# A transformer layer with top-2 experts on 8 cores: token rows stored in token order and gathered by token numbers

### What does this kernel compute?

```python
h = layernorm(x) * (1 + ca) + sa
x = x + ga * attention(h, wq, wk, wv, wo)          # 16 query heads, 8 key/value heads
h = layernorm(x) * (1 + cb) + sb                   # 2048 channels
logits = h @ router_w + router_b                   # 8 experts
topk_vals, topk_idx = top_k(logits, 2)
topk_w = softmax(topk_vals)
expert_out = silu(einsum('td,edf->etf', h, expert_w) + expert_b[:, None, :])
combined = einsum('etf,te->tf', expert_out, full_w) # the two chosen experts of each token
y = h + combined @ proj_w + proj_b
x = x + gb * norm_w * y / rms(y)
```

### What was edited?

The normalised rows of a tile are stored as they are, in token order, to a DRAM tensor `us` of 4 MB, by SyncE. `xs`, the zeros and the scatter are gone. For each of the 8192 places (64 blocks of 128) the kernel computes which token stands there: `place` splits a place into block and row, makes a one-hot row for the place's row (`rsel`) and one for its block (`asel`), the latter times the token's number in its tile and times the number of the tile's first token; TensorE multiplies them and adds up all 8 tiles in one PSUM bank (128 x 64). Places that hold no token get 0. The first blocks' token numbers are every eighth column; the further blocks' are picked by comparing and summing. All 23 blocks are gathered from `us` by GpSimd. `h2` is laid out by tile, with the tiles shifted by two places, so that `stg` overlaps tiles 0 to 5 of it and not tiles 6 and 7; a spill is one 4 KB run per partition. The first eight expert weights are loaded ahead of the gathers. The clearing of `ebc` and `oneh` moves from VectorE to GpSimd.

```diff
-    xs = nc.dram_tensor("xs", [E * T, D], BF16, kind="Internal")
+    us = nc.dram_tensor("us", [T, D], BF16, kind="Internal")
...
-    jrow = at("jrow", [128, NOV], F32, 82 * KB + 512)
-    cring = at("cring", [1, NCH, NOV], F32, 83 * KB)
-    zero = at("zero", [128, D], BF16, 168 * KB)
+    jrow = at("jrow", [128, NOV], F32, 82 * KB + 480)
+    iota = at("iota", [128, 128], F32, 82 * KB + 544)
+    cring = at("cring", [1, NCH, NOV], F32, 83 * KB + 32)
+    rsel = at("rsel", [128, 2, 2, 128], BF16, 80 * KB)
+    asel = at("asel", [128, 2, 2, 2, 64], BF16, 84 * KB)
-    h2 = at("h2", [128, DC, T], BF16, 152 * KB)
+    h2 = at("h2", [128, 8, DC, 128], BF16, 152 * KB)
...
+    pick = at("pick", [128, NOV, 64], F32, 56 * KB)
...
-    posi = nc.alloc_sbuf_tensor("posi", [128, 8, 2], U32)
+    posi = nc.alloc_sbuf_tensor("posi", [128, 2], I32)
+    ari = nc.alloc_sbuf_tensor("ari", [128, 2, 2], I32)
+    arf = nc.alloc_sbuf_tensor("arf", [128, 2, 2], F32)
+    idf = nc.alloc_sbuf_tensor("idf", [128, 64], F32)
-    gidx = nc.alloc_sbuf_tensor("gidx", [128, NOV], U32)
+    gidx = nc.alloc_sbuf_tensor("gidx", [128, NBK], U32)
...
@@ -246,6 +252,9 @@
 
     def h2_back(tc):
         return h2r[tc // 6][:, tc % 6, :, :]
+
+    def h2_tile(tc):
+        return h2[:, (tc + 2) % 8, :, :]
 
     def u_tile(tc):
         return u_rings[tc % 4 // 2][:, tc % 2, :]
...
@@ -446,12 +457,6 @@
                     elif part == 0:
                         sp.wait_ge(s_av, 64 * gg)
                     load_group(gg + 1, 2 * part, 2 * part + 2, s_kv[(gg + 1) % 2])
-                    if gg >= 5 and part == 3:
-
-                        sp.wait_ge(s_con, 1)
-                        for e in range(4 * (gg - 5), 4 * (gg - 4)):
-                            sp.dma_start(out=bass.AP(xs, e * T * D, [[D, 128], [128 * D, 8], [1, D]]),
-                                         in_=zero[:, :].unsqueeze(1).to_broadcast([128, 8, D])).then_inc(s_z, 16)
 
             sp.wait_ge(s_md, 4)
             sp.wait_ge(s_s3, 1)
...
@@ -469,10 +474,17 @@
                              in_=bass.AP(xb, tc * 128 * D, [[D, 128], [1, D]])).then_inc(s_x[tc], 16)
             def spill_h2(tc):
                 sp.wait_ge(s_h2, 4 * (tc + 1))
-                sp.dma_start(out=bass.AP(h2s, tc * 128 * D, [[D, 128], [128, DC], [1, 128]]),
-                             in_=h2[:, :, tc * 128:(tc + 1) * 128]).then_inc(s_hs, 16)
+                sp.dma_start(out=bass.AP(h2s, tc * 128 * D, [[D, 128], [1, D]]),
+                             in_=h2_tile(tc).rearrange("p c t -> p (c t)")).then_inc(s_hs[tc // 6], 16)
+
+            def store_rows(tc):
+                sp.wait_ge(s_u2, tc + 1)
+                sp.dma_start(out=bass.AP(us, tc * 128 * D, [[D, 128], [1, D]]),
+                             in_=u_tile(tc)).then_inc(s_us[tc % 4], 16)
 
             for tc in range(8):
+                if tc > 0:
+                    store_rows(tc - 1)
                 sp.wait_ge(s_x2, 4 * (tc + 1))
                 sp.dma_start(out=bass.AP(x2s, tc * 128 * D, [[D, 128], [1, D]]),
                              in_=x2[:, tc % 2, :]).then_inc(s_xs[tc % 2], 16)
...
@@ -482,24 +494,13 @@
                                              [[D, 128], [1, D]])).then_inc(s_x[tc % 3], 16)
                 if tc >= 2:
                     spill_h2(tc - 2)
+            store_rows(7)
             for r in range(2):
                 sp.dma_start(out=ebf[8 * r:8 * r + 8, :], in_=expert_b[:, :]).then_inc(s_ebl, 16)
             spill_h2(6)
             spill_h2(7)
             for i in range(2):
                 sp.wait_ge(s_xs[i], 64)
-
-            sp.wait_ge(s_lg, 8)
-            sp.wait_ge(s_hs, 128)
-            for i in range(4):
-                sp.wait_ge(s_sc[i], 64)
-            for b in range(E):
-                if b >= 4:
-                    sp.wait_ge(s_gf[b % 4], 16)
-                if b >= NSTG:
-                    sp.wait_ge(s_gq, 4 * (b - NSTG + 1))
-                sp.dma_start(out=stg[:, b % NSTG, :],
-                             in_=bass.AP(xs, b * T * D, [[D, 128], [1, D]])).then_inc(s_gf[b % 4], 16)
 
             for m in range(NCH // 2 * NGR):
                 n, lo = m // NGR, m % NGR * 4
...
@@ -636,9 +636,6 @@
                     n, e = (w - RING) // E, (w - RING) % E
                     g.wait_ge(s_em, NBK * n + e + 1)
                     g.wait_ge(s_cp, NOV * (n + 1))
-                elif w == 0:
-                    g.wait_ge(s_x2, 32)
-                    g.wait_ge(s_cv, 16 * (NCV + 8))
                 elif w == 15:
                     g.wait_ge(s_gq, 4 * NBK)
                 if w % 4 == 0:
...
@@ -647,35 +644,37 @@
                     src = bass.AP(expert_w, w * 128 * DC * EC, [[DC * EC, 128], [1, DC * EC]])
                 g.dma_start(out=wr[:, s * DC * EC:(s + 1) * DC * EC], in_=src).then_inc(s_we[w % NWE], 16)
 
-            def load_further(j):
-                b = E + j
-                g.wait_ge(s_gq, 4 * (b - NSTG + 1))
-                g.indirect_dma_start(out=stg[:, b % NSTG, :], out_offset=None, in_=xs[:, :],
-                                     in_offset=bass.IndirectOffsetOnAxis(ap=gidx[:, j:j + 1], axis=0),
+            def load_rows(b):
+                if b >= NSTG:
+                    g.wait_ge(s_gq, 4 * (b - NSTG + 1))
+                g.indirect_dma_start(out=stg[:, b % NSTG, :], out_offset=None, in_=us[:, :],
+                                     in_offset=bass.IndirectOffsetOnAxis(ap=gidx[:, b:b + 1], axis=0),
                                      ).then_inc(s_gl[b % NSTG], 16)
 
 
-            g.wait_ge(s_z, 128)
-            for tc in range(8):
-                if tc == 6:
-                    for w in range(3):
-                        load_weights(w)
-                g.wait_ge(s_pos, tc + 1)
-                for i in range(2):
-                    g.indirect_dma_start(out=xs[:, :],
-                                         out_offset=bass.IndirectOffsetOnAxis(ap=posi[:, tc, i:i + 1], axis=0),
-                                         in_=u_tile(tc), in_offset=None).then_inc(s_sc[tc % 4], 16)
+            g.wait_ge(s_cv, 16 * (NCV + 8))
+            g.wait_ge(s_x2, 24)
+            for w in (3, 4):
+                load_weights(w)
+            g.wait_ge(s_x2, 32)
+            for w in (0, 1, 2, 5, 6, 7):
+                load_weights(w)
+            g.memset(ebc[:, :], 0.0).then_inc(s_ebz, 1)
+            g.wait_ge(s_u2, 8)
+            g.memset(oneh[:, :, :], 0.0).then_inc(s_ebz, 1)
 
             for i in range(4):
-                g.wait_ge(s_sc[i], 64)
-            g.wait_ge(s_hs, 128)
+                g.wait_ge(s_us[i], 32)
+            g.wait_ge(s_hs[0], 96)
             g.wait_ge(s_gi, 1)
-            g.wait_ge(s_gf[3], 16)
-            for w in range(3, 14):
+            for b in range(E):
+                load_rows(b)
+            g.wait_ge(s_hs[1], 32)
+            g.wait_ge(s_gi, 2)
+            for w in range(8, 14):
                 load_weights(w)
-                if w >= 8:
-                    for j in range(3 * (w - 8), min(NOV, 3 * (w - 7))):
-                        load_further(j)
+                for b in range(E + 3 * (w - 8), min(NBK, E + 3 * (w - 7))):
+                    load_rows(b)
             for w in range(14, NCH * E):
                 load_weights(w)
...
@@ -819,8 +818,9 @@
                 pe.wait_ge(s_h2, 4 * (n + 1))
                 if n > 0:
                     pe.wait_ge(s_mk, n)
+                    pe.wait_ge(s_pr, n)
                 for dc in range(DC):
-                    ins = pe.matmul(P[2][:, 8 * n:8 * n + 8], h2[:, dc, n * 128:(n + 1) * 128], rwb[:, dc, :],
+                    ins = pe.matmul(P[2][:, 8 * n:8 * n + 8], h2_tile(n)[:, dc, :], rwb[:, dc, :],
                                     start=(dc == 0), stop=(dc == DC - 1))
                 ins.then_inc(s_lg, 1)
...
@@ -828,19 +828,25 @@
 
                 pe.wait_ge(s_mk, n + 1)
                 if n > 0:
-                    pe.wait_ge(s_pos, n)
-                col = P[3][:, 8 * n:8 * n + 8]
+                    pe.wait_ge(s_pr, n)
+                col = P[2][:, 64 + 8 * n:64 + 8 * n + 8]
                 ins = pe.matmul(col, before[:, :], mkb[:, n, :], start=True, stop=(n == 0))
                 if n > 0:
                     ins = pe.matmul(col, ones_bf[:, :], cumb[:, n - 1, :], start=False, stop=True)
                 ins.then_inc(s_rk, 1)
 
+            def row_ids(n):
+
+                pe.wait_ge(s_ro, n + 1)
+                for i in range(2):
+                    for part in range(2):
+                        ins = pe.matmul(P[3][:, 0:64], rsel[:, n % 2, i, :], asel[:, n % 2, i, part, :],
+                                        start=(n == 0 and i == 0 and part == 0),
+                                        stop=(n == 7 and i == 1 and part == 1))
+                ins.then_inc(s_id, 1)
+
             def turn_block(b):
-                if b < E:
-                    pe.wait_ge(s_gf[b % 4], 16 * (b // 4 + 1))
-                else:
-
```

(90 more changed lines are left out.)

### What does the profiler show before the change?

The page is one execution under the profiler, slowest core; times in us unless marked ns, Lnnn a source line. Parts: engine busy times, 40 slices in busy tenths (PEclk is TensorE's granted clock), DMA queues, the critical chain, the costliest instruction groups (busy, mean ns, idle before and its releaser), DMA issues.

```text
span 2119.2 us, 46753 instructions; the slowest of 8 cores (2088.9 to 2119.2 us)
## 1 busy us (share of the span) xinstructions
PE 1789.8 (84%) x17614; PEld 1204.4 (57%) x17813; DVE 930.0 (44%) x1713; ACT 954.3 (45%) x1554; POOL 196.9 (9%) x381
## 2 busy tenths in 40 slices
PE   1388999999998999999999889935679887886896
PEld 0244454444545666666666554424679887876443
DVE  3156321444324556555522216776734343332465
ACT  0123131222217998988998872327612222221232
POOL 1010100000000000000000000112111111110120
PEclk9999999999999999999999999965899999998898
DMA  9999934776538799898699983669598999986654
GB/s 190 174 202 230 204 78 99 175 159 126 115 78 238 216 225 235 233 227 227 223 300 345 110 144 121 210 198 244 135 189 171 202 185 193 183 164 223 242 179 159
DMA packets 143419, 400.16 MB, mean 189 GB/s; under 512 B 31312, under 2 KB 71248, under 8 KB 124368
## 3 DMA queue, kind: packets, MB, share of 16 engines
q0 software_dynamic: 44416, 158.91, 42.1%
q1 hardware_dynamic: 92000, 204.42, 31.6%
q10 hardware_dynamic: 6784, 33.82, 4.1%
HBM read 422.56 MB, written 117.19 MB: 255 GB/s over the span
## 4 chain that ended last, share of the span: by engine, by line
PE 70%; DMA 17%; DVE 5%; issue 5%; ACT 3%; POOL 1%; DVEq 0%; ACTq 0%; SPq 0%; POOLq 0%
PE ps L862 11%; PE p L789 10%; PE ps L901 10%; PE ps L779 10%; PE ps L904 8%; DMA eo<-eos 8%; PE p L754 5%; PE ps L1008 4%; DMA wm_bf<-wmod 3%; PE ps L1059 3%; PE p L1059 3%; DMA wv<-wv_t 2%; PE p L702 1%; PE p L716 1%; DMA xin<-xb 1%
## 5 line engine op out<-in xcount | busy, mean ns | idle before, releaser
L1556 ACT ACTIVATE pt<-ps,bias_g 128x1024 bf16<-128x1024 f32 x512 | 552.8, 1113 | 61.5 <-PE ps L779 57.8
L789 PEld LDWEIGHTS p<-vg,pt 128*128 128x128 bf16 x4096 | 273.1, 98 | 138.6 <-issue 33.0
L789 PE MATMUL p<-vg,pt 128*128 128x129 bf16 x4096 | 319.1, 221 | 11.6 <-DVE avs L1145 5.5
L779 PE MATMUL ps<-qu,kg 128*128 128x512 bf16 x917 | 283.3, 381 | 21.3 <-issue 9.2
L862 PE MATMUL ps<-wc,xt 128*128 128x128 bf16 x3840 | 247.6, 226 | 59.7 <-ACT eos L1612 39.7
L1438 DVE COPY wc<-wr 128x2048 bf16 x240 | 163.6, 694 | 262.2 <-PE ps L865 237.4
L862 PEld LDWEIGHTS ps<-wc,xt 128*128 128x128 bf16 x3840 | 238.8, 102 | 66.1 <-issue 65.9
L1612 ACT ACTIVATE eos<-ps 128x128 bf16<-128x128 f32 x368 | 98.3, 279 | 336.3 <-PE ps L865 252.4
L901 PE MATMUL ps<-hring,wk 128*128 128x512 bf16 x713 | 174.8, 385 | 3.6 <-ACT kst L1530 2.0
L904 PE MATMUL ps<-wv,hring 128*128 128x512 bf16 x749 | 170.2, 379 | 3.0 <-ACT vst L1537 1.4
L754 PE MATMUL p<-hown,wq 128*128 128x512 bf16 x507 | 163.0, 379 | 2.3 <-DVE qmx L1120 2.0
(11 more groups left out here) (246 smaller groups left out, 1954.9 us busy)
## 6 DMA issues: line engine op xcount, KB each, us to landing
wmf<-wmod SPq DMA_DIRECT2D x64, 1024.0 KB, 7.3
wr<-expert_w POOLq DMA_DIRECT2D x96, 512.0 KB, 15.1
xin<-xb SPq DMA_DIRECT2D x32, 1024.0 KB, 11.5
xs<-zero SPq DMA_DIRECT2D x8, 4096.0 KB, 36.6
wm_bf<-wmod POOLq DMA_DIRECT2D x32, 512.0 KB, 14.0
wbs<-expert_w POOLq DMA_DIRECT2D x32, 512.0 KB, 6.6
wr<-wbs POOLq DMA_DIRECT2D x32, 512.0 KB, 13.4
eo<-eos SPq DMA_DIRECT2D x40, 256.0 KB, 19.0
```

The source lines that it names most:

```text
L779: ins = pe.matmul(PS[:, u % 2 * 2 + i, :], kgs[gg % 2][:, kc * 128:(kc + 1) * 128], qu[:, n % 8, :], start=True, stop=True)
L789: ins = pe.matmul(P[qs // 2][:, qs % 2 * 129:qs % 2 * 129 + 129], pt[:, u % 3, i * 512 + qs * 128:i * 512 + (qs + 1) * 128], vgs[gg % 2][: ...
L1556: a.activation(pt[:, u % 3, :], PS[:, u % 2 * 2:(u % 2 + 1) * 2, :], AF.Exp, bias=bias_g[:, gg % 2:gg % 2 + 1], scale=float(1.0 / np.sqrt( ...
```

### How fast was the old version?

| what | value |
|---|---|
| median of 3 executions | 2121.22 us (2107.77 to 2267.52) |
| profiled execution | 2120.87 us |
| span of its slowest core (core 6) | 2119.2 us |
| spans of the 8 cores | 2088.9 to 2119.2 us |
| mean granted clock, core 6 | 0.950 |
| busy, TensorE / VectorE / ScalarE / GpSimd | 84% / 44% / 45% / 9% of the span |
| DMA | 400.16 MB in 143419 packets; 31312 of them under 512 B |
| the eight fills with zeros | 4096 KB each, 36.6 us to landing |
| 1268 to 1384 us (output projection): TensorE busy | 112.79 of 116 us |
| 1384 to 1418 us: TensorE busy | 12.87 of 34 us |
| 1418 to 1433 us: TensorE busy | 0 of 15 us |
| 1433 to 1470 us: TensorE busy | 19.83 of 37 us |
| 1470 to 1530 us: TensorE busy | 39.27 of 60 us |

### What happened to the run time?

Slower: a run takes 0.8% more time than it did.

The kernel became 0.8% slower: 2138.83 us as the median of 12 executions (2131.82 to 2302.87) against 2128.01 us before, ratio 1.008 with a 95% interval of 1.0053 to 1.0108. Forecast were 2101 us, between 2080 and 2119 us.

A forecast was written before the change was run, and what follows sets the result against it. The prediction took a serial handover between attention output and experts, not an engine, as the bound. Earlier start 9, second wait 6 and expert loop 5 sum to 20 us, 1%: 2101 us, 8 times in 10 between 2080 and 2119.

The forecast's parts named there:

- a second wait of 6 us: Turning after the first eight blocks: waiting from 1460.7 us until the further blocks' gather landed at 1466.9 us, mostly to go.
- VectorE's longer placing: Some nine small VectorE operations added per tile, about 0.23 us each; holding up the output projection only in the slower case.
- the sentence on the slower side: Strongest way to a slower kernel: gathers at 5 us a block plus VectorE's placing holding up the output projection, about 2165 us.
- from then on ScalarE and VectorE pace the turning: After TensorE's first block, these two engines set the turning's pace: 22.46 us for eight blocks, 2.8 us each.
- The first term: Handover from attention output to experts: without the scatter and first read, the start comes about 9 us earlier.
- that clearing: Handover: clearing oneh (2.52 us) and ebc moves to GpSimd, deducted from 6 to 7 us of placing, net +3 us.
- The zeros were written beside attention: nothing: Attention: TensorE and ScalarE pace it, so dropping the zero writes beside it changes nothing.
- The relief of the expert loop, 5 us: Expert loop, DMA share 0.89: weights that arrive earlier relieve it, given 5 us.
- The strongest case for slower: 23 gathers through one software queue at 5 us a block, plus VectorE's longer placing; slower by over 2% had chance 0.03.
- 2165 us: Whole kernel's time in the slower case, with slow gathers and the output projection held up by VectorE's placing.
- the 51 us for the gathers: Turning in the slower case: 23 blocks at 5 us instead of 2.8, costing 23 x 2.2 = 51 us.

### Why was the prediction wrong?

The prediction was 20 us faster, in three terms: the first block comes 9 us earlier, a second wait of 6 us goes, and the expert loop gains 5 us from earlier weights. The kernel became about 11 us slower by the medians, 17 us by the ratio of 1.008. Two steps failed: VectorE's longer placing was priced at nothing in the output projection, and VectorE was taken to be free when the first block is turned. A third, that the zeros cost and hide nothing, missed 4.4 us.

**The main cause is VectorE.** It was credited with free time that it did not have. With the added token work of five tiles and the preparation of the expert biases both left out, the kernel took 2124.86 us, ratio 0.9972 (0.9933 to 1.0011) to the kernel before, where the changed kernel stands at 1.008 (1.0053 to 1.0108). Even then it isn't 20 us faster; the other steps below say why. Each half was measured by itself, by the stages of all eight cores:

- *The longer placing in the output projection was priced at zero*, and named only in the sentence on the slower side. Nine more VectorE operations per tile stretched the projection from 124.8 to 129.1 us on all cores; with those of five tiles left out, and with them TensorE's four products of 0.28 us a tile, it took 124.0 us. VectorE was busy 79.6 of 116 us there before the change, which looked like slack, but every tile also passes from VectorE to ScalarE and back for its norm, and each of its small operations waits for the one before. With the new work in it that chain takes 16.85 us a tile and has no TensorE matmul among its entries; without it a tile takes 15.7 us, and TensorE's projection matmuls are 67.6% of the chain. The Trainium skill, "VectorE: DVE Perf Modes", section "The TRN2 errata — SBUF-src ops pay a fixed extra latency per instruction", says that each VectorE or ScalarE instruction that reads SBUF pays a fixed extra latency, so many small ones pay it each time. The trace agrees: an operation on 2 columns took 0.17 us, one on 128 columns 0.28 us.
- *The second wait of 6 us was to go; a longer one took its place.* The wait for the gather did vanish. But the step "from then on ScalarE and VectorE pace the turning" took for granted that VectorE is there when the first block is. The preparation of the expert biases took it until 1449.5 us, 13 us after TensorE had begun the first block, and turning all 23 blocks took 79.6 us instead of 73.1 us. Without that work it took 68.7 us. The kernel before did the same work in the shadow of the scatter and had finished it 5 us before its first block came. Even with VectorE free the turning became 4.4 us shorter, not 6. No run did the work at another place, so what moving it would give isn't shown.

**The first term held in kind: 6.2 us instead of 9.** The time from the last projection matmul to the first turned block fell from 44.5 to 38.3 us. The forecast's own terms don't give 9: 18.7 us for scatter and read, less 3 us of placing, 1.5 us of token sums and 6 to 7 us of gather are 7.2 to 8.2 us. The gather needed 5.7 us. What pulled the other way are 2.4 us by which VectorE now lags at the end of the projection (the handover was that much shorter with the token work of five tiles left out), and the clearing of two buffers, `oneh` and `ebc`. The forecast counted that clearing, 2.52 us for the first and more for the second, as saved by moving it from VectorE to GpSimd. But on all eight cores a VectorE cast of two columns beside it took 4.2 us instead of 0.17 us: it began 0.17 us after the first clearing and ended with the second, and it lies on the chain of waits. The Trainium skill, "SBUF — State Buffer", section "SBUF: two separate sides", says that VectorE in some modes and GpSimd share a pair of ports that one of them holds for a whole instruction while the other is blocked; the trace agrees in kind, with the cast held over two clearings of 1.85 and 2.60 us, one right behind the other, though no run took the clearing away.

**"The zeros were written beside attention: nothing" was wrong, in the other direction.** Attention became 4.4 us longer without them, and 5 us shorter again when the zeros alone were put back (621.3 us). The zeros had stood ahead of two stores of 4096 pieces of 4 bytes in the same queue; without them these run at once. On core 3 ScalarE then stood still for 3.9 us and TensorE for 4.67 us in one piece, TensorE's granted clock fell to 0.71 in the next 10 us, and the attention iteration took 24.8 us instead of 18.5 (23.3 to 33.8 us over the cores). With the pieces made 64 bytes long, attention takes 614.5 us in the changed kernel and 614.7 us in the kernel before. The Trainium skill, "DMA: Bandwidth & Descriptors", section "Specifications", has transfers below 512 bytes lose line rate; the trace agrees, with 0.02 MB in 20 us at 70.6% of the engines' time. The 64 byte pieces are below that size too, but there are 256 of them instead of 4096, and the two stores landed in 1.4 and 1.5 us. What cost the time was that the computing engines stood still beside the small pieces.

**The relief of the expert loop, 5 us, isn't there:** 412.1 us before, 415.1 us after, and 413.0 us with VectorE's work left out and the turning 10 us shorter. The spread from core to core, over 20 us, is too wide to exclude a few us either way.

**The strongest case for slower was right in its direction and half in its cause.** It had the gathers at 5 us a block through one queue; with VectorE free they came at 3.0 us. The part on VectorE's longer placing was the true one. How its 2165 us add up isn't stated; nothing of the 51 us for the gathers came, and the longer projection gave 4.3 us.

**What stays open.** The stages sum to +12 us, which agrees with the medians (+11) and less with the ratio. With the 64 byte stores in both kernels the ratios still differ by 0.6%, about 12 us, where projection, handover and turning explain 3.7 us. Averaged over all eight cores of the executions behind the ratios, instead of taking the slowest core, the two are 2100.4 and 2090.4 us, about 10 us apart. In another set of executions, averaged in the same way, the kernel before has 2103.4 us, the changed kernel without the token work of five tiles 2107.6 us, and without the biases' preparation too 2099.0 us, 4.4 us less than before. The rest would have to lie in the expert loop, which differs from core to core by 40 us. Over the 16 profiled cores of kernels that scatter it took 412.9 us on average (standard error 3.1), over the 48 of kernels that gather in token order 419.1 us (1.9); TensorE's clock was at 0.5 of full speed for 36.8 and 43.1 us of it, and a line fitted through all 64 leaves 0.4 us (1.5) between the kernels at an equal time at that clock. Whether the new kernel causes the lower clock or the draw did isn't settled. Nor is what exactly the engines waited for during the small stores; the next packet of the instruction queue took 1.7 to 11.0 us after them, and 0.9 to 1.4 us with the 64 byte pieces, but no run shows that the engines stood still for it.

### What carries over to other kernels?

Before you remove a wait, list what every engine does during it; work that was free there may need a new place. An engine with 69% busy time can become the limit with little added work if its work is a chain of small dependent operations with a trip to another engine in each tile: compare the length of its chain for one tile with the period of the engine that you believe in charge. And a transfer that seems useless may be hiding another one: look at what stands behind it in its queue.

### What was not expected of the hardware?

- Two stores of 8 KB in pieces of 4 bytes, 4096 pieces, ran for 17 us on core 3, and beside them ScalarE and TensorE stood still for 3.9 and 4.67 us at once; attention is 12 us shorter without them (626.4 to 614.5 us), and its spread over the cores falls from 7 us to 0.5 us.
- 32 MB of zero writes ahead of those pieces made attention 5 us shorter.
- A VectorE cast of 2 columns took 4.2 us instead of 0.17 us beside two GpSimd memsets of 1.85 and 2.60 us, on all eight cores.
